# The focal attention stage as one stream of heads, with eight unused bf16 matmuls for every four heads

**Trace summary.** The page is one execution under the profiler, slowest core; times in us unless marked ns, Lnnn a source line. Parts: engine busy times, 40 slices in busy tenths (PEclk is TensorE's granted clock), DMA queues, the critical chain, the costliest instruction groups (busy, mean ns, idle before and its releaser), DMA issues. The chain is left out here.

```text
span 1414.2 us, 21991 instructions
## 1 busy us (share of the span) xinstructions
PE 1119.9 (79%) x6014; PEld 761.2 (54%) x6015; DVE 734.8 (52%) x2363; ACT 684.1 (48%) x1978; POOL 482.8 (34%) x622
## 2 busy tenths in 40 slices
PE   5648992699999999339983687839999999996784
PEld 2526771455555554327762555625666666664563
DVE  5682226546666653662226773255555555565622
ACT  4323441357777775114432433326666766661431
POOL 0007762111111111027750046623333333333573
PEclk9668996559999999559995869959999999996897
DMA  4401113000000000401112021120000000002113
GB/s 135 157 1 47 50 43 110 0 1 1 1 0 0 0 1 0 157 15 49 48 46 61 33 102 39 47 97 1 1 2 1 1 1 1 1 1 105 45 51 84
DMA packets 42375, 54.40 MB, mean 38 GB/s; under 512 B 7072, under 2 KB 36224, under 8 KB 41136
## 3 DMA queue, kind: packets, MB, share of 16 engines
q1 hardware_dynamic: 34096, 36.54, 7.7%
q0 software_dynamic: 8192, 16.79, 4.6%
HBM read 39.65 MB, written 13.66 MB: 38 GB/s over the span
## 5 line engine op out<-in xcount | busy, mean ns | idle before, releaser
L914 DVE TENSOR_TENSOR moe_hidden<-bank,moe_silu 128x352 f32<-128x352 f32 (+1 forms) x128 | 62.4, 487 | 251.4 <-ACT moe_silu L780 251.4
L1646 POOL TENSOR_SCALAR rel_prob<-rel_prob,rel_rz 128x256 f32<-128x256 f32 x256 | 119.2, 478 | 208.0 <-DVE rel_rz L1792 207.9
L715 PE MATMUL bank<-moe_wu,moe_xgT 128*128 x512 | 176.0, 468 | 1.0 <-DVE moe_hidden L914 0.9
L615 POOL DMA_INDIRECT moe_xg<-moe_tokens,moe_source x128 | 125.5, 981 | 150.1 <-DVE moe_source L897 112.3
L1753 ACT ACTIVATE rel_prob<-rel_prob,rel_nmax 128x256 f32<-128x256 f32 x256 | 127.1, 499 | 86.3 <-DVE rel_nmax L1785 86.3
L621 POOL DMA_INDIRECT moe_results<-moe_y,moe_target x128 | 125.7, 982 | 73.3 <-DVE moe_y L920 55.6
L1296 PE MATMUL bank<-foc_prob,foc_v 128*32 128x256 f32 x512 | 138.0, 397 | 1.7 <-ACT foc_prob L1369 1.7
L1450 DVE TENSOR_REDUCE foc_nmax<-bank 128x2 f32<-128x512 f32 x128 | 88.5, 691 | 92.7 <-PE bank L1265 88.2
L248 PE MATMUL bank<-identity,stream_n 128*128 128x128 f32 x128 | 34.5, 430 | 127.5 <-DVE stream_n L207 73.8
L1376 ACT ACTIVATE foc_junk<-bank,foc_nmax 128x256 f32<-128x256 f32 x256 | 118.3, 470 | 34.3 <-DVE foc_nmax L1450 33.8
L1785 DVE CUSTOM_DVE_ANT_0 rel_prob<-bank,rel_bias 128x256 f32<-128x256 f32 x256 | 93.3, 421 | 57.3 <-PE bank L1697 57.3
(11 more groups left out here) (304 smaller groups left out, 2295.1 us busy)
## 6 DMA issues: line engine op xcount, KB each, us to landing
moe_back<-moe_results SPq DMA_DIRECT2D x24, 256.0 KB, 4.2
moe_wu<-in_ffn_up SPq DMA_DIRECT2D x2, 2816.0 KB, 10.2
moe_wu<-in_ffn_up SPq DMA_DIRECT2D x2, 2048.0 KB, 8.3
rel_flip<-rel_table SPq DMA_DIRECT2D x1, 3072.0 KB, 10.3
moe_wd<-in_ffn_down SPq DMA_DIRECT2D x2, 1536.0 KB, 14.5
moe_tokens<-stream_n SPq DMA_DIRECT2D x8, 256.0 KB, 8.4
moe_xg<-moe_tokens,moe_source POOLq DMA_INDIRECT x128, 2.6
moe_results<-moe_y,moe_target POOLq DMA_INDIRECT x128, 2.3
```

Source lines behind the costliest of these rows:

```text
L615: pool.indirect_dma_start(xg[k % UNROLL][:, :], None, tokens.ap(), bass.IndirectOffsetOnAxis(ap=source[:, k:k + 1], axis=0)).then_inc(gath ...
L715: ins = pe.matmul(c.bank[2 * half + t % 2][:, 0:F], xgT[t % 2][:, :], w, start=True, stop=True)
L1646: ins = pool.tensor_scalar(part, part, rz[:, k % PRING, j, t:t + 1], 1.0, ALU.mult, ALU.mult)
```

**Timings so far.**

| | before |
|---|---|
| median of 3 runs | 1421.26 us (1417.22 to 1429.24) |
| profiled execution, its own time | 1416.0 us |
| span of its profile | 1414.2 us |
| TensorE busy over the span | 1119.9 us (79%) |
| VectorE, ScalarE busy over the span | 734.8 us (52%), 684.1 us (48%) |
| first to last score matmul of the focal layer | 263.0 to 563.1 us |

**Task.**

```python
x = x + _L0_attn_b_ref(_layernorm(x, axis=-1), ...)

def _L0_attn_b_ref(x, Wqkv, bqkv, Wproj, bproj, focal_alpha, focal_gamma):
    ...
    attn = jnp.einsum('bhqd,bhkd->bhqk', q, k) * SCALE
    attn = jax.nn.softmax(attn, axis=-1)
    attn = jnp.power(attn, focal_gamma[0]) * focal_alpha[0]
    attn = attn / (attn.sum(axis=-1, keepdims=True) + 1e-06)
    out = jnp.einsum('bhqk,bhkd->bhqd', attn, v)
    out = out.transpose(0, 2, 1, 3).reshape(b, n, c)
    return out @ Wproj.T + bproj
```

**Patch.** The rounds become one stream of steps, one for each of the 128 heads. At a step TensorE computes the first scores of head g and the second scores of head g - 9, with the matmuls of the two in turn; first scores have three banks. The weighing is done for a block of four heads at once, the token half outermost and the head innermost, into one bank; there are eight buffers of probabilities. At two of every four steps TensorE also runs four bf16 matmuls of 512 columns on a constant tile into the bank of the sums, before the block's weighing overwrites it; nothing reads their results. The copy of a batch's input on GpSimd is gone, the loop with register addresses is written out, and raw, high and low parts of the projections have two buffers.

```diff
-    LOOPS = (B - 4) // 2
+    BLOCKS = B * NBLK
+    HEADS_ALL = B * HEADS
+    LAG = 9
+    STEPS = range(-16, HEADS_ALL + 44)
...
-        raw = c.sb("foc_raw", [P, 2, N])
-        high, low = c.sb("foc_high", [P, 2, N], F32R), c.sb("foc_low", [P, 2, N], F32R)
+        raw = c.sb("foc_raw", [P, 2, 2, N])
+        high, low = c.sb("foc_high", [P, 2, 2, N], F32R), c.sb("foc_low", [P, 2, 2, N], F32R)
...
+        spare = c.sb("foc_spare", [P, CH], BF16)
...
-        z1, zpow = c.sb("foc_z1", [P, 2, HEADS, TPB]), c.sb("foc_zpow", [P, 2, HEADS, TPB])
+        z1, zpow = c.sb("foc_z1", [P, 3, HEADS, TPB]), c.sb("foc_zpow", [P, 2, HEADS, TPB])
         junk = c.sb("foc_junk", [P, 2, TPB, N])
-        prob = [c.sb(f"foc_prob{i}", [P, TPB, N]) for i in range(2)]
+        prob = [c.sb(f"foc_prob{i}", [P, TPB, N]) for i in range(2 * HPB)]
...
-        s1_bank, s2_bank = (lambda h: c.bank[h % 2]), (lambda h: c.bank[2 + h % 2])
-        o_bank, proj_bank = (lambda blk: c.bank[4 + blk % 2]), c.bank[6]
+        s1_bank, s2_bank = (lambda g: c.bank[(0, 1, 5)[g % 3]]), (lambda g: c.bank[2 + g % 2])
+        o_bank, proj_bank = c.bank[4], c.bank[6]
...
+        def at(step, first, every, count):
+
+            i = (step - first) // every
+            return range(i, i + 1) if (step - first) % every == 0 and 0 <= i < count else ()
+
+        projections = lambda step: at(step, -16, HEADS, B)
+        spreads = lambda step: at(step, -7, HPB, BLOCKS)
+        value_projections = lambda step: at(step, 4, HEADS, B)
+        nmax_turns = lambda step: at(step, 6, HPB, BLOCKS)
+        sums = lambda step: at(step, 15, HPB, BLOCKS)
+        o_turns = lambda step: at(step, 20, HPB, BLOCKS)
+        out_turns = lambda step: at(step, 39, HEADS, B)
+        outputs = lambda step: at(step, 43, HEADS, B)
...
+            def scores(g1, g2):
+
+                work = []
+                if 0 <= g1 < HEADS_ALL:
+                    if g1 % HPB == 0:
+                        pe.wait_ge(qk_ready, g1 // HPB + 1)
+                    if g1 >= 3:
+                        pe.wait_ge(e1_done, g1 - 2)
+                    n, blk, r = g1 // HEADS, g1 % HEADS // HPB, (g1 % HPB) * ROWS
+                    work.append((s1_bank(g1), q1[n % 2], k1[n % 2], blk, r, s1_done))
+                if 0 <= g2 < HEADS_ALL:
+                    if g2 % HPB == 0:
+                        pe.wait_ge(q2_ready, g2 // HPB + 1)
+                    if g2 >= 2:
+                        pe.wait_ge(prob_ready, g2 - 1)
+                    n, blk, r = g2 // HEADS, g2 % HEADS // HPB, (g2 % HPB) * ROWS
+                    work.append((s2_bank(g2), k1[n % 2], q2, blk, r, s2_done))
                 for t in range(TPB):
-                    ins = pe.matmul(s1_bank(h)[:, t * N:(t + 1) * N], q1[n % 2][r:r + ROWS, blk, t * P:(t + 1) * P],
-                                    k1[n % 2][r:r + ROWS, blk, :], start=True, stop=True)
-                ins.then_inc(s1_done, 1)
-
-            def turn_nmax(n, it, blk):
-
-                pe.wait_ge(nmax_ready, nth(it, n, NBLK, blk))
+                    for bank, still, moving, blk, r, done in work:
+                        ins = pe.matmul(bank[:, t * N:(t + 1) * N], still[r:r + ROWS, blk, t * P:(t + 1) * P],
+                                        moving[r:r + ROWS, blk, :], start=True, stop=True)
+                        if t == TPB - 1:
+                            ins.then_inc(done, 1)
...
-            def weigh(n, it, h):
-
-                blk, r = h // HPB, (h % HPB) * ROWS
...
-                pe.wait_ge(prob_ready, nth(it, n, HEADS, h) + 2)
...
+            def weigh(m):
+
+                n, blk = m // NBLK, m % NBLK
+                if blk == 0:
+                    pe.wait_ge(v_ready, n + 1)
+                if m >= 1:
+                    pe.wait_ge(oT_ready, m)
+                pe.wait_ge(prob_ready, (m + 1) * HPB)
                 for t in range(TPB):
-                    ins = pe.matmul(s2_bank(h)[:, t * N:(t + 1) * N], k1[n % 2][r:r + ROWS, blk, t * P:(t + 1) * P],
-                                    q2[r:r + ROWS, blk, :], start=True, stop=True)
-                ins.then_inc(s2_done, 1)
-
-            def weigh(n, it, h):
-
-                blk, r = h // HPB, (h % HPB) * ROWS
-                if h == 0:
-                    pe.wait_ge(v_ready, nth(it, n, 1, 0))
-                if h % HPB == 0:
-                    pe.wait_ge(oT_ready, nth(it, n, NBLK, blk))
-                pe.wait_ge(prob_ready, nth(it, n, HEADS, h) + 2)
+                    for h in range(blk * HPB, (blk + 1) * HPB):
+                        r = (h % HPB) * ROWS
+                        ins = pe.matmul(o_bank[r:r + ROWS, 0:N], v[n % 2][:, t, h, :], prob[h % (2 * HPB)][:, t, :],
+                                        start=(t == 0), stop=(t == TPB - 1))
+                ins.then_inc(av_done, 1)
...
+            def keep_busy(m):
+
+                if m >= 0:
+                    pe.wait_ge(oT_ready, m + 1)
+                for _ in range(4):
+                    pe.matmul(o_bank[:, :], spare[:, 0:P], spare[:, :], start=True, stop=True)
+
+            for step in STEPS:
+                if 0 <= step - LAG < HEADS_ALL and step % HPB in (2, 3):
+                    keep_busy((step - 18) // HPB)
+                scores(step, step - LAG)
+                for kind, when in ((weigh, sums), (turn_nmax, nmax_turns), (turn_o, o_turns), (turn_out, out_turns),
+                                   (output, outputs), (project, projections), (project_v, value_projections),
+                                   (spread, spreads)):
+                    for i in when(step):
+                        kind(i)
...
+            for step in STEPS:
+                g = step - LAG
+                if 0 <= g < HEADS_ALL:
+                    act.wait_ge(s2_done, g + 1)
+                    if g % HPB == 0 and g >= 2 * HPB:
+                        act.wait_ge(av_done, g // HPB - 1)
+                    act.activation(prob[g % (2 * HPB)][:, :, :].rearrange("p t n -> p (t n)"), s2_bank(g)[:, :], ACT.Exp,
+                                   scale=gamma[:, 0:1]).then_inc(prob_ready, 1)
+                g = step
+                if 0 <= g < HEADS_ALL:
+                    par, h = g // HEADS % 2, g % HEADS
+                    act.wait_ge(max_done, g + 1)
+                    if g >= 2:
+                        act.wait_ge(e1_done, g - 1)
+                    if h == 0 and g >= 3 * HEADS:
+                        act.wait_ge(zpow_ready, g // HEADS - 2)
+                    for t in range(TPB):
+                        ins = act.activation(junk[:, g % 2, t, :], s1_bank(g)[:, t * N:(t + 1) * N], ACT.Exp,
+                                             bias=nmax[:, par, h, t:t + 1], accum_out=z1[:, g // HEADS % 3, h, t:t + 1])
+                    ins.then_inc(e1_done, 1)
...
+            for step in STEPS:
+                if 0 <= step < HEADS_ALL:
+                    maximum(step)
+                for m in at(step, HPB - 1, HPB, BLOCKS):
+                    spread_nmax(m)
+                for kind, when in ((take_oT, sums), (add_nmax, nmax_turns), (take_o, o_turns), (take_outT, out_turns),
+                                   (add_output, outputs), (take_projection, projections),
+                                   (take_v, value_projections), (take_spread, spreads)):
+                    for i in when(step - 1):
+                        kind(i)
+                for n in at(step, -11, HEADS, B):
+                    take_low(n)
+                for n in at(step, 35, HEADS, B):
+                    normalise(n)
...
```

More of the change, by code:

```diff
@@ L1230, in _, with take_bank, project @@
             pe.wait_ge(placed_f, 1)
[L1231 to L1236, removed]
+            pe.wait_ge(spare_made, 1)
+            uses = {"proj": 0, "turn": 0}
+            def take_bank(name, free):
+                if uses[name]:
+                    pe.wait_ge(free, uses[name])
+                uses[name] += 1
+            def project(n):
+                take_bank("proj", proj_free)
+                x = c.xnT[:, n * N:(n + 1) * N]
@@ L1245, in spread @@
                 for which in range(2):
                     dst = proj_bank[:, which * N:(which + 1) * N]
-                    pe.matmul(dst, places[:, 2 * which, i, :], high[:, which, :], start=True, stop=False)
-                    ins = pe.matmul(dst, places[:, 2 * which + 1, i, :], low[:, which, :], start=False, stop=True)
+                    pe.matmul(dst, places[:, 2 * which, i, :], high[:, n % 2, which, :], start=True, stop=False)
+                    ins = pe.matmul(dst, places[:, 2 * which + 1, i, :], low[:, n % 2, which, :], start=False, stop=True)
@@ L1304, in turn_o, with turn_out @@
+            def turn_o(m):
+                pe.wait_ge(oT_ready, m + 1)
+                take_bank("turn", turn_free)
+                for t in range(TPB):
+                    ins = pe.transpose(right[:, t * P:(t + 1) * P], oT[m % 2][:, t * P:(t + 1) * P], c.ident[:, :])
```

(154 more changed lines are left out.)

147 lines of the change are left out of this document (40 added, 107 removed).

**After the run.** Run time went up by 2.1%.

The changed kernel takes 1445.56 us (median of 4 runs, 1442.12 to 1460.56); the kernel before takes 1421.62 us in the same comparison. It is 24 us slower by the medians, where 60 us less were forecast. The ratio is 1.0212, 95% interval 1.0147 to 1.0276; it is not the ratio of the two medians (1.0168), and it puts the loss at 30 us. The profiled execution of the changed kernel took 1448.61 us, its span is 1446.8 us.

The account below looks back on a forecast made before the run. TensorE was taken to bound the steady focal stage. Its block terms, 1.5 + 2.6 + 1.3 + 1.9 = 7.3 us, gave 240 us of scores instead of 300: 1421 - 60 = 1361 us, 8 times in 10 between 1337 and 1392 us.

Parts of the forecast that it names:

- 1.8 us busy and nothing idle: Focal stage, per head: a 7.3 us block of four heads gives 1.8 us a head, with waits kept hidden.
- the overlap of four column groups: Focal weighing: neighbouring matmuls write different column groups, taking a block from 4.2 us to perhaps 1.3 us.
- the sum: TensorE's focal block of four heads: 1.5 + 2.6 + 1.3 + 1.9 = 7.3 us, 1.8 us a head.
- 1.5 for the rest: TensorE's focal block: 1.5 us left for all work besides score matmuls and weighing.
- 2.6 for scores: TensorE's focal block: a head's four score matmuls take 0.66 us, 2.6 us for four heads.
- 1.3 for the weighing: TensorE's focal block: weighing with four column groups takes perhaps 1.3 us, where it took 4.2 us.
- 1.9 for unused matmuls: TensorE's focal block: eight unused matmuls of 512 columns cost 1.9 us, from 256 columns in 0.12 us.
- A fall of the clock: Focal stage: low clock for a third of blocks adds 80 us, 1441 us; slower by over 1% had chance 0.06.
- a third score bank and a deeper lag would keep the waits hidden: Focal stream: these two should keep waits hidden; no time for waits was included in the block.
- the batches no longer fill and drain apart: Focal scores: 128 + 9 steps replace nine rounds of 17; 240 us forecast where scores ran 300 us.

**Why the prediction was wrong.**

The main cause is that TensorE stands idle for VectorE between its bursts of work and that its granted clock falls, about as much of the one as of the other. Over 180 us of the focal stage (315 to 495 us) the changed kernel takes 2.69 us a head: TensorE is busy 2.11 us, at a mean clock of 0.78, and idle 0.57 us. Before the change it took 2.17 us, 2.13 us busy at 1.00 and 0.04 us idle. Forecast were 1.8 us busy and nothing idle. In 12 us in which the changed kernel held the full clock, TensorE was busy 1.4 us a head, with 11.9 matmuls a head where the 180 us have 12.9. From this, as an estimate, some 0.6 us a head of its 2.11 us are the price of the lower clock.

Two parts of the change bring this about, each shown by a pair of kernels that differ in it alone. The first is the weighing of four heads at once. In the new stream without any unused matmuls, with two banks for the sums, the granted clock over the 180 us is 0.53, the longest wait for VectorE is 2.1 us and the kernel takes 1425.12 us. With one head weighed at each step and the same banks, the clock is 1.00, the longest wait is 1.2 us and the kernel takes 1401.56 us. The overlap makes the weighing cheaper by 0.58 us a head, the clock takes all of that back, and the waits grow by 0.13 us a head. Whether the clock fell for the missing work or for the longer waits was not separated. The second part is the eight unused matmuls. They raise the clock from 0.53 to 0.78 only, TensorE's idle time rises from 0.43 to 0.57 us a head, and they cost more than they bring: with them the kernel takes 1445.56 us, without them 1424.75 us, 21 us less. The new stream with neither part was a gain: 1401.56 us against 1425.01 us in the same comparison, ratio 0.9865.

Point by point:

- That the overlap of four column groups makes the weighing cheap was right. Forecast were 1.3 us for a block of four heads; at the full clock the trace has 1.07 us for 16 matmuls where 4 took 1.05 us before, and 37.1 us in all where 138.0 us were. The Trainium skill, "TensorE: Matmul & The Clock Gate", section "Measured speedup vs the span model", has a speedup of 2.38 for three column tiles of 32. Here four column groups gave 4 x 1.05 / 1.07 = 3.9 by the durations, and 138.0 / 37.1 = 3.7 over the stage, though part of it ran at the low clock. Not forecast was that the scores overlap too: the four matmuls of a head take 0.43 us at the full clock, where the sum kept the 0.66 us of before, 0.9 us too much for a block.
- One step that failed is the clock. Every term of the sum (1.5 for the rest, 2.6 for scores, 1.3 for the weighing, 1.9 for unused matmuls, 7.3 us a block) was taken at 1.00, as in the kernel before. There TensorE was full, 176.81 of 180 us. It need not be full for that: with one head weighed at each step it held 1.00 with 156.01 us busy, and shorter waits. A fall of the clock was named in the prediction as the strongest way to slower, 1441 us, at a chance of 0.06 for everything slower; that account had no waits in it, and that its time is near the measured 1445.56 us is in part luck. Measured was a mean clock of 0.78 and 2.69 us a head over the 180 us, where 1.8 us a head was forecast. In the 12 us in which the changed kernel held 1.00 with ScalarE full, a head took 1.5 us.
- The trace shows the clock fall at a wait: TensorE stood 2.14 us for VectorE to free the projection bank, and the matmuls of 256 columns behind the wait were 0.21 us apart, not 0.12 us. The Trainium skill's page "TensorE: Matmul & The Clock Gate", section "HAM oscillation — how this bites in real kernels", describes a kernel whose bursts of matmuls are shorter than the waits between them and whose clock falls every time. The trace agrees in that the clock falls at a wait. It differs in that the waits are short, 1.6 to 2.5 us, and for VectorE instead of DMA, and the bursts between them can be longer than they are: without the unused matmuls TensorE worked 8 us on end behind a wait of 2.14 us (from 486.16 us), all of it at the low clock.
- The unused matmuls were taken at 0.24 us each. At a steady clock of 1.00 that was right: 256 of them added 59 us, 0.23 us each. In the changed kernel they took 0.377 us each, 96.5 us in all instead of 61, since many ran at the low level (0.47 us each behind the wait). Even where TensorE had idle time they were paid in full, in the one place that was tried, in front of the scores.
- The other step that failed is that a third score bank and a deeper lag would keep the waits hidden. TensorE was idle 38 us of 180 us after (3 us before), and all of it was for VectorE, behind the shared banks of the projections and of the transposes. The sum had nothing for this. The two projections now free their bank one step before its next use, and those waits alone come to 18.6 us of the stretch. Neither the third bank nor the lag bears on them. The weighing of one head at each step, 1.05 us behind the scores, covers about 1 us of each: with it TensorE idled 24 us, and the kernel was faster than before. A kernel without these waits was not measured.
- That the batches no longer fill and drain apart was right in sign and smaller in size. With the weighing put back and the clock at 1.00, a head took 2.22 us, no less than the 2.17 us before, and the scores ran 286.8 us instead of 300 us. How much of that is fill and drain, and how much the clock, which was 0.74 over the first 60 us there and 0.50 in the kernel before until 316 us, was not separated.

How much the clock would give if the four-head weighing ran at 1.00 throughout was not measured; no kernel here held both.

**What to carry to other kernels.**

What a matmul gains by overlap can be lost again in clock and in waits: compute the sum at both levels of the clock, and look which waits TensorE is left with before the work that covered them is taken away. Unused matmuls in front of the scores were no cure for waits: each cost 0.23 us at the full clock, and twice that right behind a wait, at the low one. To remove the wait by a bank or a schedule is what the traces suggest to try first; no run here did it. A good control is to put back one grouping only and read the granted clock and the waits beside the time.

**What the runs showed that was not expected.**

- TensorE was busy 148 of 180 us (82%) with the clock at 0.53, and 156 of 180 us (87%) with the clock at 1.00. Slices of 4 us that are full can stay at 0.50. Slices of the change without its unused matmuls, the columns as in the other tables by stretch:

```profile
484.00:488.00 4.00, 1.86 (x10) 1.43 (x8) 1.77 (x5) 1.71 (x5) 1.86 (x2) 0.50 0.00 0
488.00:492.00 4.00, 4.00 (x29) 1.91 (x27) 3.42 (x11) 3.27 (x10) 4.00 (x1) 0.50 0.00 0
492.00:496.00 4.00, 2.34 (x12) 1.77 (x10) 3.05 (x9) 3.29 (x10) 0.15 (x1) 0.50 0.01 2
```

  Busy time in a profile does not by itself tell the level.
- More work made a kernel faster: one head a step, with 1.05 us of weighing a head instead of 0.47 us, was 23 us faster. The work stood where TensorE would have waited.
- Weighing two heads at once was no compromise: 1432.79 us, slower than four at once (1425.12 us) and one at once (1401.56 us), at a mean clock of 0.69 between theirs.
- The order of the loops within a block did not change the overlap: 1.95 us against 1.93 us for the 16 matmuls at the low clock.
